# One-hot bias matmul per slot, gate at eviction, combine in token pairs, 32 half pieces cast ahead, one late load per weight buffer

**Trace summary.** How to read it: one execution, slowest core, us unless ns; L and a number is a source line. 1 busy time by engine, 2 the same in 40 slices (tenths; PEclk the granted TensorE clock), 3 DMA queues, 4 the chain that set the end, 5 groups by cost and what they waited for, 6 DMA issues and landing times.

```text
span 1430.7 us, 17790 instructions; the slowest of 8 cores (1404.9 to 1430.7 us)
## 1 busy us (share of the span) xinstructions
PE 1110.2 (78%) x5880; PEld 548.0 (38%) x5880; DVE 428.7 (30%) x925; ACT 297.3 (21%) x361; POOL 253.2 (18%) x308
## 2 busy tenths in 40 slices
PE   2899999999999999568399919987957467456833
PEld 1344444444444444223144416553523233223411
DVE  3565323247444444000356541100111111101223
ACT  4566234410000011011134313321101011010100
POOL 2000101010101010000000024543533242142211
PEclk9999999999999999799799959998978788777976
DMA  9943679999999999997973288977999899798554
GB/s 232 238 149 119 105 90 124 125 151 125 140 119 136 122 136 125 140 124 128 210 244 145 89 265 281 268 192 231 305 204 200 163 183 184 168 191 189 175 162 133
DMA packets 64338, 243.50 MB, mean 170 GB/s; under 512 B 13232, under 2 KB 33832, under 8 KB 54400
## 3 DMA queue, kind: packets, MB, share of 16 engines
q0 software_dynamic: 32864, 156.88, 63.3%
q1 hardware_dynamic: 30816, 78.68, 17.7%
q10 hardware_dynamic: 576, 6.82, 1.6%
HBM read 365.06 MB, written 79.17 MB: 311 GB/s over the span
## 4 chain that ended last, share of the span: by engine, by line
PE 49%; DMA 29%; DVE 6%; issue 5%; another core or an unknown queue 3%; SPq 2%; ACT 2%; DVEq 2%; POOL 0%; ACTq 0%; POOLq 0%
PE ps L274 39%; DMA y<-yd 19%; PE ps L427 4%; DMA x<-x_all 3%; PE ps L322 3%; DMA xs<-x_all 2%; DMA yd<-stg,dst 1%; DVE xc L950 1%; DVE xc L947 1%; DMA xg<-x2d,idx 1%; SPq L1173 1%; DMA eb<-e_b 1%; DVE bn L769 1%; DMA xc<-x1d 1%
## 5 line engine op out<-in xcount | busy, mean ns | idle before, releaser
L274 PE MATMUL ps<-xlnT,wr 128*128 128x512 bf16 x2560 | 569.3, 385 | 49.2 <-DMA wr<-w_q 32.5
L274 PEld LDWEIGHTS ps<-xlnT,wr 128*128 128x128 bf16 x2560 | 252.5, 99 | 361.2 <-issue 72.1
L427 PE MATMUL ps<-ring,xg 128*128 x1840 | 359.1, 357 | 0.8 <-issue 0.6
L427 PEld LDWEIGHTS ps<-ring,xg 128*128 128x128 bf16 x1840 | 184.8, 103 | 160.8 <-issue 44.0
L1085 POOL DMA_INDIRECT yd<-stg,dst x115 | 117.1, 1019 | 337.3 <-ACT stg L604 302.1
L604 ACT ACTIVATE stg<-ps 128x416 f32<-128x416 f32 (+1 forms) x115 | 58.9, 512 | 465.8 <-PE ps L427 365.6
L322 PE MATMUL ps<-wo,yT 128*128 128x512 bf16 x512 | 116.4, 384 | 7.9 <-DVE x L762 6.7
L947 DVE SCALAR_TENSOR_TENSOR xc<-y,wgt,xc 128x416 f32<-128x416 f32 x32 | 20.9, 653 | 278.5 <-DMA y<-yd 274.5
L441 PE MATMUL ptr<-eb,gT 8*128 8x416 bf16 (+1 forms) x26 | 10.1, 388 | 116.9 <-DVE xc L938 65.4
L708 DVE SCALAR_TENSOR_TENSOR pb<-ps,bcol,kT 128x512 bf16<-128x512 f32 x64 | 47.9, 750 | 110.6 <-PE ps L274 110.6
L322 PEld LDWEIGHTS ps<-wo,yT 128*128 128x128 bf16 x512 | 49.4, 99 | 66.3 <-issue 12.1
(11 more groups left out here) (152 smaller groups left out, 637.4 us busy)
## 6 DMA issues: line engine op xcount, KB each, us to landing
e_wb<-e_w POOLq DMA_DIRECT2D x40, 832.0 KB, 47.3
xs<-x_all SPq DMA_DIRECT2D x16, 1024.0 KB, 8.8
y<-yd SPq DMA_DIRECT2D x64, 208.0 KB
wr<-w_k POOLq DMA_DIRECT2D x16, 512.0 KB, 31.2
wr<-w_v POOLq DMA_DIRECT2D x16, 512.0 KB, 17.2
wo<-w_o POOLq DMA_DIRECT2D x4, 2048.0 KB, 71.6
wr<-w_q POOLq DMA_DIRECT2D x16, 512.0 KB, 70.8
x<-x_all SPq DMA_DIRECT2D x8, 1024.0 KB, 7.2
```

What stands on the lines that cost most here:

```text
L274: mm = te.matmul(ps[:, :], self.wr[seq % NR][:, dc, :], xh[:, dc, lo:lo + CH], start=(dc == 0), stop=(dc == ND - 1))
L427: mm = te.matmul(ps[:, 0:W], self.xg[j][:, dc * 128:(dc + 1) * 128], self.ring[:, bass.ds(v - self.RB, W * 2)].bitcast(BF16), start=(dc == ...
```

**Timings so far.**

- median of 3 runs: 1426.85 us (1424.63 to 1429.37)
- profiled execution: 1432.35 us, span 1430.7 us, granted clock of the cores 0.901 to 0.911
- TensorE busy: 1110.2 us (78%)
- chain that ended last, by engine: PE 49%, DMA 29%, DVE 6%
- its largest DMA part: `y<-yd`, 19%
- line 441, bias matmul: 26 matmul records, 116.9 us idle ahead of them
- first expert matmul / last: 862.3 us / 1408.3 us
- DMA: 243.50 MB, mean 170 GB/s

**Computes.**

```python
D, E, TOPK = 2048, 8, 2
x = x + attn(layernorm(x))                  # rope, summed K*V, W_in, W_out
xf = layernorm(x)                           # ffn, per token
logits = xf @ gate_w.T
top_w, top_i = top_k(logits, 2)
gates = scatter(softmax(top_w))             # two experts per token
y   = einsum('td,edo->eto', xf, expert_w) + expert_b[:, None, :]
out = einsum('te,eto->to', gates, y)
x = x + out
```

**Change tried.** The gate of each slot's rows is brought into slot order by a one-hot matmul (in three bf16 parts), and ScalarE multiplies by it when it evicts. The bias is a 17th matmul of each slot, on 8 rows, with the slot's expert as a one-hot. The combine is two plain adds on tiles of 2 x 128 tokens, in which a partition holds two tokens side by side; the residual is kept in DRAM by chunks. `e_wb` shrinks from 20 expert chunks to 16. EARLY is empty, so each weight buffer has one load a chunk, at its LATE slot.

```diff
-EARLY = [2, 5, 8, 11, 14, 17]
+EARLY = []
 LATE = [7, 15, 17, 18, 19, 20, 21, 22]
-CAST = [(0, e) for e in range(4, NE)] + [(c, e) for c in (1, 2) for e in range(NE)]
+CAST = [(0, e) for e in range(4, NE)] + [(1, e) for e in range(NE)] + [(2, e) for e in range(4)]
...
+            if c == 0 and j == 0:
+                te.wait_ge(S("eh"), 1)
+            if j == 0:
+                te.wait_ge(self.d_eb[c % 2], 16 * (c // 2 + 1))
...
+                te.matmul(ps[:, 0:W], self.xg[j][:, dc * 128:(dc + 1) * 128],
+                          self.ring[:, bass.ds(v - self.RB, W * 2)].bitcast(BF16),
+                          start=(dc == 0), stop=False)
+            te.matmul(ps[:, 0:W], sm["eh"][0:NE, j:j + 1].to_broadcast([NE, 128]), self.eb[c % 2][:, 0:W],
+                      start=False, stop=True).then_inc(S("mm"), 1)
...
-                if 0 < c < NC - 1 and j in BIAS:
-                    bias((c - 1) * NTO + BIAS.index(j))
...
             s.activation(out=self.stg[n % NSTG][:, 0:WC[c]], in_=self.ps[G % NB][:, 0:WC[c]],
-                         func=AF.Copy).then_inc(S("yev"), 1)
+                         func=AF.Identity, scale=sm["gs"][:, j:j + 1]).then_inc(S("yev"), 1)
...
         def combine(m):
...
+            v.wait_ge(self.d_xc[m % 2], 16 * (m // 2 + 1))
             v.wait_ge(self.d_yl, 32 * (m + 1))
-            v.scalar_tensor_tensor(out=xc[:, 0:W], in0=self.y0[:, 0:W], scalar=sm["wgt"][:, t, 0:1],
...
+            v.tensor_add(out=xc, in0=xc, in1=y0)
+            v.drain()
+            v.tensor_add(out=xc, in0=xc, in1=y1).then_inc(S("cmb"), 1)
...
-            if 18 <= seq:
+            if 18 <= seq < 42:
                 piece()
-            if 18 <= seq < 38 and seq % 2 == 0:
+            if 18 <= seq < 34 and seq % 2 == 0:
                 piece()
...
+            s.dma_start(out=self.x1a[:, t * 128:(t + 1) * 128, :].rearrange("c p w -> p c w"),
+                        in_=self.x1[t % 4][:, 0:1664].rearrange("p (c w) -> p c w", c=4)).then_inc(self.d_x1[t % 4], 16)
...
+        def pairs(a, g):
+            return a[g * 256:(g + 1) * 256, :].rearrange("(p i) w -> p (i w)", i=2)
```

More of the change, by code:

```diff
@@ L36 @@
 RS = 16 * 416 * 2
-EARLY = [2, 5, 8, 11, 14, 17]
+EARLY = []
 LATE = [7, 15, 17, 18, 19, 20, 21, 22]
-CAST = [(0, e) for e in range(4, NE)] + [(c, e) for c in (1, 2) for e in range(NE)]
+CAST = [(0, e) for e in range(4, NE)] + [(1, e) for e in range(NE)] + [(2, e) for e in range(4)]
 PIECES = [(c, e, h) for c, e in CAST for h in range(2)]
 NSTG = 4
-NXC = 3
-BIAS = [2, 5, 8, 10, 13, 16, 18, 21]
-BIAS_L = [1, 3, 5, 6, 8, 10, 12, 14]
+NG = 4
 KORD = [0, 4, 1, 5, 2, 6, 3, 7, 8, 9, 10, 11, 12, 13, 14, 15]
@@ L129, in declare @@
         Z = E + 1664 * NSTG
[L130 to L137, removed]
+        GAP = B + 72 * K
+        self.xc = [sb("xc0", [128, 2, 416], F32, Z), sb("xc1", [128, 2, 416], F32, GAP)]
+        self.y0 = sb("y0", [128, 2, 416], F32, Z + 3328)
+        self.y1 = sb("y1", [128, 2, 416], F32, Z + 2 * 3328)
+        EB = Z + 3 * 3328
+        self.eb = [sb(f"eb{i}", [NE, 416], BF16, EB + 832 * i) for i in range(2)]
+        self.fin = [[sb(f"fin{g}_{k}", [128, 2, 384], F32, B + 3072 * (3 * g + k)) for k in range(3)]
+                    for g in range(NG)]
         def pack(o, end, items):
@@ L147, in declare @@
         pack(E + 4096, Z, [("hot", [128, 2 * NTO, 3, NS], BF16)])
-        pack(Z, GT, [
+        pack(GAP, GAP + 4096, [("hotg", [128, 2 * NTO, 3, NS], BF16)])
+        pack(Z, EB, [
             ("iota_f", [128, 128], BF16), ("iota_p", [128, 1], F32), ("ones", [128, 128], F32),
@@ L167, in declare @@
             ("map", [128, 3, NS], F32), ("dst0", [128, NS], F32), ("wrap", [128, NS], F32),
-            ("inv", [128, NS], F32), ("dif", [128, NTO, 2], F32), ("g0", [128, NTO, NE], BF16),
+            ("inv", [128, NS], F32), ("dif", [128, NTO, 2], F32), ("wgt", [128, NTO, 2], F32),
+            ("gp", [128, 3, 2 * NTO], BF16), ("gres", [128, 2, 2 * NTO], F32), ("gmap", [128, 3, NS], F32),
+            ("gsum", [128, NS], F32), ("low", [128, 2 * NE, NE], F32), ("cmp", [128, NS, NE], F32),
             ("early", [128, NE], F32), ("wrow", [128, NE], F32), ("skip", [128, 2, NE], F32), ("ends", [128, NE], F32),
         ])
[L171 to L174, removed]
+        pack(EB, EB + 1664, [("te", [128, 2 * NE, NE], F32), ("qm", [128, 2 * NTO, NE], F32)])
+        pack(EB + 1664, nc.sbuf_usable_end, [
             ("ident", [128, 128], BF16), ("idx", [128, NS], U32), ("dst", [128, NS], U32), ("tab", [128, 24], I32),
-            ("wgt", [128, NTO, 2], F32), ("gbf", [128, NTO, NE], BF16), ("wid", [128, 2, NE], U32),
+            ("wid", [128, 2, NE], U32), ("gs", [128, NS], F32), ("eh", [128, NS], BF16),
         ])
-        self.x1d = nc.dram_tensor("x1d", [TO, D], F32).ap()
+        self.x1a = nc.dram_tensor("x1a", [NC - 1, TO, 416], F32).ap()
+        self.x1b = nc.dram_tensor("x1b", [TO, 384], F32).ap()
         self.x2d = nc.dram_tensor("x2d", [TO, D], BF16).ap()
         self.yd = [nc.dram_tensor(f"yd{c}", [2 * TO, WC[c]], F32).ap() for c in range(NC)]
-        self.e_wb = [nc.dram_tensor(f"e_wb{c}", [NE, 128, ND * WC[c]], BF16).ap() for c in range(3)]
+        self.e_wb = [nc.dram_tensor(f"e_wb{c}", [n, 128, ND * WC[c]], BF16).ap() for c, n in enumerate((4, NE, 4))]
         self.ps = [nc.alloc_psum_tensor(f"ps{i}", [128, 512], F32) for i in range(NB)]
@@ L201, in declare @@
         self.d_y = [sem(f"d_y{i}") for i in range(NSTG)]
-        self.d_xc = [sem(f"d_xc{i}") for i in range(NXC)]
-        self.d_cs = [sem(f"d_cs{i}") for i in range(NXC)]
+        self.d_xc = [sem(f"d_xc{i}") for i in range(2)]
+        self.d_cs = [sem(f"d_cs{i}") for i in range(2)]
         self.d_yl = sem("d_yl")
         self.d_fx = sem("d_fx")
-        self.d_fy = [sem(f"d_fy{i}") for i in range(NTO)]
-        self.d_eb = sem("d_eb")
+        self.d_fy = [sem(f"d_fy{i}") for i in range(NG)]
+        self.d_eb = [sem(f"d_eb{i}") for i in range(2)]
         self.d_bc = sem("d_bc")
@@ L215, in declare @@
                   "idx", "tab", "wid", "tr3", "trea", "treb", "dst", "yev",
-                  "dif", "wgt", "gbf", "gtr", "gT", "opr", "bm", "bmr", "cmb", "fout"):
+                  "dif", "wgt", "hotg", "gx", "gs", "eh", "opr", "cmb", "fout"):
             self.small["s_" + n] = sem("s_" + n)
@@ L426, in expert, with gates @@
                                              max_val=self.RB + 7 * RS + dc * W * 2, out_of_modulus=2)
[L427 to L442, removed]
+                te.matmul(ps[:, 0:W], self.xg[j][:, dc * 128:(dc + 1) * 128],
[3 more added lines that the diff above has]
+                      start=False, stop=True).then_inc(S("mm"), 1)
+        def gates():
+            te.wait_ge(S("hotg"), 1)
+            for i in range(2 * NTO):
+                mm = te.matmul(self.psm[:, 160:160 + 3 * NS], self.oh[:, i, :],
+                               sm["hotg"][:, i, :, :].rearrange("p a b -> p (a b)"),
+                               start=(i == 0), stop=(i == 2 * NTO - 1))
+            mm.then_inc(S("gx"), 1)
         transpose3(0)
@@ L450, in pe @@
                     transpose3(j + 2)
[L451 to L456, removed]
-                if 0 < c < NC - 1 and j in BIAS:
-                    bias((c - 1) * NTO + BIAS.index(j))
[L459 to L462, removed]
+                if c == 0 and j == 0:
+                    gates()
     def act(self, s):
@@ L609, in act @@
             s.wait_ge(self.d_pc[e], 32)
-            s.dma_start(out=self.wbuf(buf(e), 0), in_=self.e_wb[0][e]).then_inc(self.d_first[e], 16)
+            s.dma_start(out=self.wbuf(buf(e), 0), in_=self.e_wb[0][e - 4]).then_inc(self.d_first[e], 16)
         s.wait_ge(S("dif"), 1)
@@ L614, in act @@
         untranspose3(1)
+        s.wait_ge(S("gs"), 1)
         for c in range(NC):
@@ L910, in dve @@
                      in1=sm["top"][:, :, 0:1]).then_inc(S("dif"), 1)
+        v.tensor_scalar(out=sm["eh"][:, :], in0=sm["ej"][:, :], scalar1=sm["iota_p"][:, 0:1], scalar2=None,
+                        op0=ALU.is_equal).then_inc(S("eh"), 1)
         v.wait_ge(S("wgt"), 1)
[L912 to L915, removed]
+        gate = sm["wgt"][:, :, :].rearrange("p a b -> p (a b)")
+        v.tensor_copy(out=sm["gp"][:, 0, :], in_=gate)
         v.drain()
-        v.tensor_add(out=sm["gbf"][:, :, :], in0=sm["gbf"][:, :, :], in1=sm["g0"][:, :, :]).then_inc(S("gbf"), 1)
+        v.tensor_sub(out=sm["gres"][:, 0, :], in0=gate, in1=sm["gp"][:, 0, :])
+        v.drain()
+        v.tensor_copy(out=sm["gp"][:, 1, :], in_=sm["gres"][:, 0, :])
+        v.drain()
+        v.tensor_sub(out=sm["gres"][:, 1, :], in0=sm["gres"][:, 0, :], in1=sm["gp"][:, 1, :])
+        v.drain()
+        v.tensor_copy(out=sm["gp"][:, 2, :], in_=sm["gres"][:, 1, :])
+        v.drain()
+        for k in range(3):
+            o = v.tensor_tensor(out=sm["hotg"][:, :, k, :], in0=sm["hot"][:, :, 0, :],
```

(133 more changed lines are left out.)

**Estimate beforehand.** The prediction took the weight loads to bound the expert stage once TensorE's waits at the bias matmul go. Its sum was 1427 - 69 + 10 - 25 = 1343 us, stated as 1350 us, range 1312 to 1400.

**After the run.** Faster: a run takes 5.4% less time than it did.

| | before | after |
|---|---|---|
| median | 1428.11 us | 1347.24 us |
| ratio to before, 95% interval | | 0.9459 (0.939 to 0.9528) |
| span of the profiled execution | 1430.7 us | 1345.8 us |
| first expert matmul starts | 862.3 us | 823.3 us |
| last expert matmul starts | 1408.3 us | 1324.2 us |

The ratio is taken from the means of the fast runs and so isn't that of the two medians: here the kernel before has four runs, one of them (1459.13 us) in the slower state of the chip.

A forecast was written before the change was run, and what follows sets the result against it.

The forecast's parts named there:

- These three waits, 117 us, go.: From 1048 us on, TensorE's waits at the bias matmul for `xc` (65.4 us), `eb` (33.4) and `fin` (18.0) would vanish.
- holds nobody up until the end: In the expert stage, the combine would no longer delay TensorE, since the bias closes each slot's own accumulation.
- That the weight loads take over as the limit: In the expert stage, weight loads replace the three waits as limit, each 1.7 MB load costing about 10 us.
- The train of bursts: Seven loads issued from slot 15 on take 70 us, about 85 with other traffic; an fp32-fed chunk takes about 107 us.
- near 500 us: Length of the expert stage with the bursts of weight loads, against 569 us in the kernel before.
- 25 as gained: Ahead of the experts eight 832 KB pieces go, 6.7 MB or 52 us of DMA time, of which 25 us count.
- The bias matmul at 0.17 us: The extra bias matmul adds 115 x 0.17 = 20 us of TensorE work, about 10 us of it on the path.
- 69 less 10: Expert stage: 69 us off from 569 to near 500 us, less 10 us of extra bias matmul on the path.

**Why the prediction came out right in its total, and where its steps missed.**

The forecast was 1350 us; the kernel took 1347.24 us, 5.4% less than before. The main cause of the measured outcome is that the combine of each chunk, a serial chain of round trips (load `y0` and `y1` from DRAM, add, store), no longer sets the end: it has 16 trips where it had 32, and its last one is over at 1313 us, before TensorE's last matmul (1324.2 us). The changed kernel with the combine by single tokens again took 28 to 30 us more (ratio 0.9655, against 0.9459 for the changed kernel and 0.945 for the same paired kernel with TensorE made to wait for the combines, on the chip of the single tokens). Between the traces of these last two, the single tokens have TensorE's last matmul 13 us earlier and the last combine 36 us later.

The kernel before without its bias product gained 24 us (0.9834). That is the most that the tie of TensorE to the combine was worth there, as the additions and matmuls of the product went with it. The fewer cast pieces gave some 12 us by the run that put them back, but the intervals of that run and of the changed kernel overlap.

- **The step that failed: "These three waits, 117 us, go."** The prediction took TensorE's waits at the bias matmul as the price, and the combine as work that "holds nobody up until the end". In the kernel before without the bias product, TensorE's last matmul started at 1305.4 us instead of 1408.3, but the combines ran to 1365 us and the kernel ended 84 us behind TensorE. Between the two traces that is 103 us off TensorE's end and 41 off the kernel's; against the kernel before on the same chip the kernel gained 24. The waits were the shadow of a chain with its own length. And in the changed kernel, making TensorE wait for the combines' additions again changed nothing that was measured (0.945), since they were now in time. The pairing, which the prediction gave no term, is what made the room. The 117 us weren't even the whole of the waits: the bias product goes by turns to three PSUM banks (TensorE's output buffers), and for the one that the trace calls `psm` the kernel before has two more lines from 1048 us on, which make it 141 us:

```profile
PE psm L441 <- DVE xc L938: 13.1, 3, 5.9
PE psm L441 <- DMA eb<-e_b: 11.3, 1, 11.3
```

- **That the weight loads take over as the limit** was right. Those loads are waited for 87.4 us, the DMA engines are 0.95 to 1.01 busy from 1101 to 1272 us, and their price was right too: from 1223 to 1272 us queue 0 moved 7.88 MB in 94% of 49 us, so 1.7 MB take 46.1 / 4.6 = 10.0 us, the forecast 10. That is an estimate, with the few scatters in these bytes priced like the weights.
- **The train of bursts** was roughly right. The load that is issued at slot 15 was issued at 971, 1078 and 1199 us in chunks 1 to 3, so cycles of 106 and 122 us, where 94 and 107 were forecast. The last long stop of TensorE was at slot 6 (5.9 us in chunk 3, 5.3 in chunk 4), not at slot 8 (1.2 us in chunk 3, none in chunk 4). From first expert matmul to the end the forecast had "near 500 us" plus 10, and the trace shows 522.5. Spreading the loads again changed the time by nothing that was measured (0.9446), so the single late load is neither a gain nor a loss to within the intervals (some 10 us to either side).
- **"25 as gained" ahead of the experts** was too small by itself: the trace shows 39.0 us, of which 28.5 are the wait for w_q (32.5 to 4.0). But it isn't all kept. With the 40 pieces put back the first expert matmul was 41 us later and the expert matmuls took 28 us less, as four loads were bf16 again; the net was 12 us. Of these 12 us the overlap of the intervals leaves the size open. In the kernel before, the same cut in pieces brought the first expert matmul 47 us forward and the end 7 us.
- **The bias matmul at 0.17 us** was sized too small. Two slots of chunk 1 that nothing delays are 2.81 us apart in the kernel before, at slots without a bias matmul, and 3.20 us after, both at a granted clock of 1.00 (2.4 GHz). That is 0.39 us for each of 115 slots, 45 us of TensorE. The kernel before paid it too, at the slots behind which one of its 40 bias matmuls stood, so that the net is 75 x 0.39 = 29 us. These are the evictions that follow the slots, before (without a bias matmul between the first two, with one between the last two) and after (start, us):

```profile
965.47 0.52 ACT L604 ACTIVATE stg<-ps 128x416 f32<-128x416 f32 x1 [2.30 <-PE ps L427]
968.28 0.52 ACT L604 ACTIVATE stg<-ps 128x416 f32<-128x416 f32 x1 [2.30 <-PE ps L427]
...
988.87 0.52 ACT L604 ACTIVATE stg<-ps 128x416 f32<-128x416 f32 x1 [2.30 <-PE ps L427]
992.07 0.52 ACT L604 ACTIVATE stg<-ps 128x416 f32<-128x416 f32 x1 [2.68 <-PE ps L427]
```
```profile
917.50 0.61 ACT L596 ACTIVATE stg<-ps,gs 128x416 f32<-128x416 f32 x1 [2.59 <-PE ps L434]
920.70 0.61 ACT L596 ACTIVATE stg<-ps,gs 128x416 f32<-128x416 f32 x1 [2.59 <-PE ps L434]
```

By the two traces the expert stage gained 46 us where 59 (69 less 10) were forecast, and the part ahead of it 39 where 25 were: errors of 13 and 14 us that cancelled. That the total came so close is luck. From the kernel before to the changed one with single tokens it is 49 us (0.9655), and from there to pairs 28 to 30, together 77 to 79 of the 77 to 81 us of the whole change. Of the 49, the 24 of the bias product and the 12 of the pieces are had by single runs and needn't add up; the other 13 or so, among them the second buffer for `eb`, are open.

A round trip for 128 tokens took 5.8 us behind TensorE's end, in the changed kernel with single tokens (DMA engines 0.67 busy from 1305 to 1365 us). For 256 tokens it took about 9.4 us in the changed kernel, with scatters still beside it (combines at 1283.9, 1294.0, 1303.4 and 1312.1 us; DMA engines 0.70 busy from 1272 to 1325 us). Twice the data for 1.6 times the time: as far as the two stretches compare, part of a trip doesn't grow with its size. The Trainium skill's page "SBUF — State Buffer", section "The DMA setup-cost knee", has each DMA pay a roughly fixed 2 us beside its bytes; the 5.8 and 9.4 us agree in direction. The runs don't separate fewer trips from longer packets, since single tokens go back to rows of 1664 bytes where pairs have 3328.

**What to carry to other kernels.**

A wait on the busiest engine is not a price until it is known how long the chain behind it is: lay out that chain's own round trips, from its first to its last, and see where it would end if nobody waited for it. If a serial chain of loads, small adds and stores is nearly as long as the stage, halving the number of its trips can be worth more than untying it: here it gave 28 to 30 us, where untying gave at most 24 before it and nothing that was measured behind it. A gain ahead of a stage that is bound by transfers may be kept only in part when it was got by moving transfers into that stage: here some 12 of 41 us.

**What the runs showed of the hardware that was not expected.**

A matmul on 8 rows and 416 columns, appended to a slot's 16 of 128 rows, cost 0.39 us of pitch (2.81 to 3.20 us), although the 16 take 2.81 together, 0.18 each. It cost the same whether its stationary operand was one column repeated (changed kernel) or a full table of 8 x 128 (kernel before), and whether it went into the slot's own bank or into another one.

The clock granted to TensorE was higher in the changed kernel, 0.928 to 0.935 over the cores against 0.901 to 0.911, with TensorE busy 84% of the span against 78%. From 1218 to 1272 us, 27.0 of which it waited for weights, it was granted 0.69, a mix of its two levels, 1.2 and 2.4 GHz. There the 16 matmuls of a slot that started behind such a wait took 4.3 to 5.2 us, and 2.8 us from 1277 to 1324 us, where none waited.
